# Reordering the hand-over from gated attention to the quantised feed-forward, with the lower rows normalised on ScalarE

### What is the reference?

```python
x = x + xattn(layernorm(x), ctx, ctx)          # focused linear attention over 4 x 4096 context rows
# gated cumulative attention
qkv = layernorm(x) @ W_qkv.T + b_qkv;  q, k, v = split(qkv)
g = sigmoid(layernorm(x) @ W_gate.T + b_gate)
x = x + q * cumsum(k * v, axis=1) * g
# feed-forward with NVFP4 fake quantisation: blocks of 16, an fp8 scale for each block, fp4 values
h = fake_quant(layernorm(x))
hidden = silu(h @ fake_quant(gate_w).T) * (h @ fake_quant(up_w).T)
x = x + fake_quant(hidden) @ fake_quant(down_w).T
```

### What was edited?

In ScalarE's list the lower half's normalisation is added (`normalise(3, x_hat3)`), and the two helper passes of each half, the weight copies, the table load and `rows_oct(1)` change places. In TensorE's list the two halves of gate tile 6 are put together, the weight transposes and running sums move behind gate tiles 6 and 7, and the transposes of the upper rows move ahead of `gate_up(4)` and `gate_up(5)`. In VectorE's list the lower half's normalisation is taken out, its block scales and scaling move behind `gate_tile(6)` and `run(5)`, its codes move behind `gate_tile(7)`, and the upper half's codes move from behind the first chunk's block maxima to among the first four `hidden` calls. The other lines move unchanged.

```diff
--- before.py
+++ after.py
@@ -680,29 +680,30 @@
             rstd_guess(3)
             act.preload_act_table_set(SIGMOID)
             gate_tile(5)
+            normalise(3, x_hat3)
             weight_oct(0, 0)
             weight_oct(0, 1)
+            gate_tile(6)
+            weight_oct(1, 0)
             spread_fp8(3, x_fp4[:, 0:T * D // 2], blk_fp8[:, 0:P // 2])
-            weight_oct(1, 0)
             weight_oct(1, 1)
-            gate_tile(6)
+            gate_tile(7)
+            act.preload_act_table_set(NAT_LOG_EXP)
             half_step(3, slice(0, T * D // 2))
             weight_oct(2, 0)
             weight_oct(2, 1)
-            gate_tile(7)
             rows_oct(0)
-            act.preload_act_table_set(NAT_LOG_EXP)
             rstd_guess(4)
             act.preload_act_table_set(SILU)
             silu_half(0)
             silu_half(1)
+            spread_fp8(4, x_fp4[:, T * D // 2:T * D], blk_fp8[:, P // 2:P])
+            half_step(4, slice(T * D // 2, T * D))
             silu_half(2)
-            spread_fp8(4, x_fp4[:, T * D // 2:T * D], blk_fp8[:, P // 2:P])
             silu_half(3)
-            half_step(4, slice(T * D // 2, T * D))
+            rows_oct(1)
             silu_half(4)
             silu_half(5)
-            rows_oct(1)
             for c in range(CHUNKS):
                 more = c + 1 < CHUNKS
                 spread_fp8(5 + c, hid_fp4, blk_fp8[:, :])
@@ -991,22 +992,23 @@
             pe.wait_ge(quad_in_sbuf, LAST_QUAD)
             weight_oct(0, 0)
             weight_oct(0, 1)
-            gate_half(6, 0)
+            gate_tile(6)
+            running(5)
             weight_oct(1, 0)
             weight_oct(1, 1)
-            gate_half(6, 1)
-            running(5)
+            gate_tile(7)
+            running(6)
             weight_oct(2, 0)
             weight_oct(2, 1)
-            gate_tile(7)
-            running(6)
+            running(7)
             rows_oct(0)
-            running(7)
-            pe.wait_ge(gate_read, T - 1)
+            pe.wait_ge(gate_read, T)
             pe.wait_ge(oct_in_sbuf, FFN_OCTS + 1)
-            for i in range(6):
+            for i in range(4):
                 gate_up(i)
             rows_oct(1)
+            gate_up(4)
+            gate_up(5)
             pe.wait_ge(oct_in_sbuf, FFN_OCTS + 2)
             for c in range(CHUNKS):
                 for i in range(4 * c + 6, min(4 * c + 10, 4 * CHUNKS)):
@@ -1383,11 +1385,6 @@
             half_rows = [flat(x_hat3)[:, part] for part in halves]
             half_blocks = [slice(h * P // 2, (h + 1) * P // 2) for h in range(2)]
             lower, upper = halves
-
-            def normalise_rows(tiles):
-                for t in range(T)[tiles]:
-                    step(dve.tensor_scalar(x_hat3[:, t, :], xs[:, t, :], mv[:, t, 0:1], rstd[:, t:t + 1],
-                                           ALU.subtract, ALU.mult))
 
             def row_block_scales(h):
 
@@ -1433,32 +1430,38 @@
             gate_tile(4)
             run(3)
             mean_variance(3)
-            refine(3)
-            normalise_rows(LOWER)
+            refine_for_act(3)
             gate_tile(5)
-            settle()
-            row_block_scales(0)
-            scale_to_fp4(half_rows[0], blk_rcp[:, half_blocks[0]], lower)
             run(4)
             gate_tile(6)
             run(5)
+            dve.wait_ge(x_hat_ready, 2 * T + T // 2)
+            row_block_scales(0)
+            scale_to_fp4(half_rows[0], blk_rcp[:, half_blocks[0]], lower)
+            gate_tile(7)
             cut_to_code(3, lower)
             settle()
             clip_q(lower)
             settle()
             times_fp8(3, x_fp4, x_fp4_ready, lower)
-            gate_tile(7)
             run(6)
             run(7)
             mean_variance(4)
             refine(4)
-            normalise_rows(UPPER)
-            hidden(0)
-            hidden(1)
+            for t in range(T // 2, T):
+                step(dve.tensor_scalar(x_hat3[:, t, :], xs[:, t, :], mv[:, t, 0:1], rstd[:, t:t + 1],
+                                       ALU.subtract, ALU.mult))
             settle()
             row_block_scales(1)
+            hidden(0)
             scale_to_fp4(half_rows[1], blk_rcp[:, half_blocks[1]], upper)
+            hidden(1)
+            cut_to_code(4, upper)
             hidden(2)
+            settle()
+            clip_q(upper)
+            settle()
+            times_fp8(4, x_fp4, x_fp4_ready, upper)
             hidden(3)
 
             def finish_rows(c):
@@ -1475,11 +1478,7 @@
                 block_max(hid[c % 2], amax[:, :])
 
             chunk_max(0)
-            cut_to_code(4, upper)
             settle()
-            clip_q(upper)
-            settle()
-            times_fp8(4, x_fp4, x_fp4_ready, upper)
             limit_blocks(1)
             settle()
             magic_of_blocks(blk_scale[:, :], blk_magic[:, :])
```

### What did one profiled run look like?

How to read it: one execution, slowest core, us unless ns; L and a number is a source line. 1 busy time by engine, 2 the same in 40 slices (tenths; PEclk the granted TensorE clock), 3 DMA queues, 4 the chain that set the end, 5 groups by cost and what they waited for, 6 DMA issues and landing times.

```text
span 497.1 us, 6004 instructions
## 1 busy us (share of the span) xinstructions
PE 393.6 (79%) x1877; PEld 305.7 (61%) x1880; DVE 452.5 (91%) x775; ACT 357.6 (72%) x937; POOL 16.2 (3%) x32
## 2 busy tenths in 40 slices
PE   2997758999998798798798798477899799455564
PEld 1875546888787687687687687366674345113233
DVE  4698979999999999999999999999988687989983
ACT  2569678999879779779779779746359466556642
POOL 4001420000000000000000000000000000000000
PEclk9998797999999999999999999787999999757757
DMA  7942000221122022022022020220200000000001
GB/s 239 360 163 85 0 2 0 86 84 47 40 86 73 13 84 71 16 84 67 19 86 64 21 86 17 70 84 0 86 0 0 1 1 1 1 0 0 22 21 42
DMA packets 27102, 27.65 MB, mean 56 GB/s; under 512 B 1216, under 2 KB 26816, under 8 KB 27072
## 3 DMA queue, kind: packets, MB, share of 16 engines
q1 hardware_dynamic: 26704, 27.27, 17.3%
q0 software_dynamic: 224, 0.01, 0.0%
q10 hardware_dynamic: 144, 0.00, 0.0%
HBM read 26.22 MB, written 1.05 MB: 55 GB/s over the span
## 4 chain that ended last, share of the span: by engine, by line
DVE 70%; PE 20%; ACT 6%; issue 3%; DMA 1%; SPq 0%; ACTq 0%
DVE focus_words L1177 7%; DVE mask L1235 7%; DVE focus_words L1163 6%; PE bank L764 5%; PE bank L904 5%; DVE merge L1211 3%; DVE sorted L1193 3%; DVE sorted L1194 3%; DVE level L1186 3%; DVE level L1187 3%; DVE sorted L1107 3%; PE bank L732 2%; PE bank L941 2%; DVE amax L1076 2%; DVE sorted L1199 2%
## 5 line engine op out<-in xcount | busy, mean ns | idle before, releaser
L764 PE MATMUL bank<-WkT,rows_T 128*128 128x256 f32 x512 | 125.8, 396 | 24.1 <-ACT rows_T L422 24.1
L870 PE MATMUL bank<-ctx_words,focus_words 128*128 128x257 f32 x512 | 120.4, 395 | 29.1 <-ACT focus_words L511 29.1
L870 PEld LDWEIGHTS bank<-ctx_words,focus_words 128*128 128x128 f32 x512 | 102.5, 203 | 43.8 <-ACT focus_words L511 31.9
L764 PEld LDWEIGHTS bank<-WkT,rows_T 128*128 128x128 f32 x512 | 98.3, 198 | 41.0 <-ACT rows_T L422 28.2
L511 ACT ACTIVATE focus_words<-focus_words,row_scale 128x256 f32<-128x256 f32 x136 | 56.2, 503 | 34.4 <-DVE row_scale L1179 34.4
L500 ACT ACTIVATE focus_words<-focus_words,shift,ff 128x256 f32<-128x256 f32 x136 | 79.8, 588 | 0.6
L422 ACT ACTIVATE rows_T<-bank 128x512 f32<-128x512 f32 x78 | 43.4, 600 | 22.2 <-PE bank L732 22.2
L467 ACT ACTIVATE focus_words<-bank 128x256 f32<-128x256 f32 x136 | 50.3, 385 | 7.0 <-PE bank L764 5.8
L1163 DVE SCALAR_TENSOR_TENSOR focus_words<-focus_words,key_and,key_xor 128x2048 int32<-128x2048 int32 x17 | 39.9, 2345 | 2.8 <-ACT focus_words L467 2.8
L1235 DVE TENSOR_TENSOR mask<-focus_words,fifth 128x2048 bf16<-128x2048 f32 x17 | 38.8, 2284 | 0.1
L1177 DVE TENSOR_TENSOR focus_words<-focus_words,mask 128x2048 f32<-128x2048 f32 x17 | 38.1, 2241 | 0.0
(11 more groups left out here) (188 smaller groups left out, 598.8 us busy)
## 6 DMA issues: line engine op xcount, KB each, us to landing
ctx_words<-in_ctx_dram SPq DMA_DIRECT2D x32, 512.0 KB, 3.9
ctx_words<-in_L_ffn_gate_w_dram SPq DMA_DIRECT2D x2, 1024.0 KB, 7.6
ctx_words<-in_L_ffn_up_w_dram SPq DMA_DIRECT2D x2, 1024.0 KB, 8.7
xs<-in_x_dram SPq DMA_DIRECT2D x4, 256.0 KB, 5.0
ctx_words<-in_L_ffn_down_w_dram SPq DMA_DIRECT2D x2, 512.0 KB, 9.5
ctx_words<-in_L_ffn_down_w_dram SPq DMA_DIRECT2D x1, 1024.0 KB, 4.9
out_dram<-xs SPq DMA_DIRECT2D x4, 256.0 KB, 2.1
focus_words<-in_L_attn_W_qkv_dram SPq DMA_DIRECT2D x1, 768.0 KB, 8.3
```

The costliest lines, as they stand in the source:

```text
L764: ins = pe.matmul(proj_bank[m][:, t * D:(t + 1) * D], rows_T[:, m % 2, 2 * t + k, :], WT[:, k, :], start=(k == 0), stop=(k == KT - 1))
L870: ins = pe.matmul(sum_bank[k][:, 0:GW], heads_half(expo[slot][:, t, :], k), ctx_ring[:, s, t, :], start=(s == 0 and t == 0), stop=(s == PE ...
```

### How fast was the old version?

| what | before |
|---|---|
| median of 3 runs | 499.09 us (498.85 to 499.66) |
| the profiled execution | 498.85 us, span 497.1 us |
| VectorE (DVE) busy | 452.5 us, 91% of the span |
| TensorE (PE) busy | 393.6 us, 79% |
| ScalarE (ACT) busy | 357.6 us, 72% |
| chain that ended last, by engine | DVE 70%; PE 20%; ACT 6%; issue 3% |
| 406 to 424 us: busy | PE 17.71, DVE 13.88, ACT 12.68 us; granted clock 1.00 |
| 424 to 441 us: busy | PE 7.85, DVE 15.95, ACT 9.71 us; granted clock 0.63 |

### What was expected?

VectorE was taken as the bound. Codes 2.8 us later and upper-half waits of some 0.5 us were summed as 499.1 + 3.2 = 502.3 us, less a little for overlapping waits: 502.1 us, range 499.9 to 504.0.

### What happened to the run time?

New time over old: 1.0079, so slower.

The changed kernel took 501.81 us (median of 22 runs, 499.57 to 503.37), the one before 497.12 us (22 runs, 495.07 to 499.88). The ratio is 1.0079, 95% interval 1.0062 to 1.0094: slower by about 3.9 us (0.0079 of 497.12). The two medians lie 4.69 us apart, at the upper edge of that interval, and the two means 3.85 us: most runs of the kernel before lie in three groups, near 495.5, 497 and 499.3 us, and its median falls into the middle one.

The account below looks back on a forecast made before the run.

Parts of the forecast that it names:

- The saved normalisation on VectorE brings nothing, since VectorE would have waited for tile 5 anyway: Lower rows on VectorE: the four normalisations taken off (1.38 us) lay where it would have waited for tile 5 anyway.
- The rival of the prediction: Tiles 6 and 7 come 0.9 us earlier, 1.38 us of normalisation lay on the path: 498.0 us; chance of faster 0.09.
- Tile 6 comes about 0.9 us sooner on TensorE: TensorE, gate tile 6: the change brings it forward by about 0.9 us from 413.8 us.
- VectorE idles from 410.0 to 413.5 us, then runs the scale chain, and its codes end 2.8 us later: Lower rows on VectorE: idle for tile 6, 4.4 us scale chain until 420.0, codes 422.7 to 424.3, 2.8 us later.
- The upper half's codes among the hidden tiles cost some 0.5 us: Stretch before the first hidden chunk's scaling: the upper codes wait for the half step and SiLU, some 0.5 us.
- Waits overlap, so a little comes off: Whole sum: a little taken off 502.3 us for overlapping waits, giving 502.1 us.
- The part behind keeps its length: From the first hidden chunk's scaling on: the 57 us behind it keep their length.

### Why was the prediction right, and where its size was off?

The measured time, 501.81 us against 497.12 us for the kernel before, is a loss of 3.9 us by the ratio (1.0079, 1.0062 to 1.0094) and of 4.7 us between the medians. The prediction added up 3.2 us, took a little off for waits that overlap, and named 502.1 us, 3.0 above the 499.09 us of the three runs that it started from.

That it came within 0.3 us of the measured time is in part luck. Over 22 runs the kernel before took 497.12 us, so the start was 2.0 us too high, and the rise was too small by 0.9 us (by the ratio) to 1.7 us (by the medians). The direction and the path are what the runs bear out. They are judged below on the changed stretch, from the statistics of the lower rows to the scaling of the first hidden chunk: 35.70 us before and 39.35 us changed, so 3.65 us more in the profiled executions.

The main cause is the place of the lower rows' quantisation chain. The block scales and the scaling moved behind gate tile 6 on VectorE, and the codes moved behind gate tile 7 and behind ScalarE's table load and half step. With that chain alone put back, on both engines, the kernel took 497.72 us (ratio to before 1.0013, 0.9990 to 1.0036), and the changed stretch became 2.48 us shorter, out of its loss of 3.65 us. Before, TensorE set the pace up to tile 7 (busy for 19.20 of 19.49 us), and the chain lay in VectorE's waits. Changed, the pace is set by tile 6, then the chain on VectorE and ScalarE by turns, and TensorE waits 2.70 us for a copy of ScalarE's.

- **"The saved normalisation on VectorE brings nothing, since VectorE would have waited for tile 5 anyway": right.** Its 1.38 us, and a wait of 0.36 us behind them, became a wait of 1.58 us. With the normalisation alone moved to ScalarE the kernel took 497.08 us (ratio 1.0003, 0.9973 to 1.0032), and the stretch grew by 0.60 us, because the weight copies on ScalarE started later and held TensorE's transposes. The rival of the prediction, that these 1.38 us lay on the path and the time falls by 1.1 us, is out.
- **"Tile 6 comes about 0.9 us sooner on TensorE": right in size, 0.85 us.** In the changed kernel VectorE starts on tile 6 9.07 us behind the lower statistics, against 9.92 before, and everything in the chain hangs on that start, so by the timeline the loss would be larger without it. With the lower chain put back the upper rows' statistics are there 0.86 us sooner than before. TensorE's new order alone was not run.
- **"VectorE idles from 410.0 to 413.5 us, then runs the scale chain, and its codes end 2.8 us later": right.** The wait was 3.84 us, the codes' first instruction stood 18.18 us behind the lower statistics (predicted 422.7 less 404.63, or 18.1), the codes were done and the sums of tiles 6 and 7 began 2.84 us later, and so did the upper statistics.
- **What the prediction did not separate: which of the waits carries the price.** With VectorE's scales alone put back ahead of tile 6 the kernel took 500.27 us, only 0.47 us less in the stretch: the 3.84 us of idle time ahead of tile 6 were gone, and 3.86 us stood ahead of tile 7. With the table load alone put behind the half step it took 499.86 us, 1.07 us less. Only both sides of the chain together, scales and codes on VectorE and spread and half step on ScalarE, gave 2.48 us. The waits stand in series, each behind the other engine's list.
- **"The upper half's codes among the hidden tiles cost some 0.5 us": the mechanism right, the size too small.** It measured 0.81 us. The new waits for the half step and the SiLU are 0.46 and 0.15 us, and VectorE was busy 0.18 us longer in the window (15.37 against 15.19 us). With this part of the change alone the kernel took 498.70 us (ratio 1.0023, 0.9997 to 1.0048), and the stretch grew by 0.80 us. This is the term that was too small. The prediction's own 2.8 and 0.5 make 3.3 and not 3.2.
- **"Waits overlap, so a little comes off" (0.2 us): not borne out.** The measured parts, 2.84 and 0.81 us, add up to the whole 3.65 us.
- **"The part behind keeps its length": nearly.** From the scaling of the first hidden chunk to that of the last it took 42.14 us against 42.54, at a granted clock of 0.73 against 0.66.

The parts left over when the lower chain is put back, +1.17 us, are the upper half's 0.81 us and another 0.36 us: a wait of 1.52 us where there was 0.30, less the 0.86 us by which the upper statistics come sooner. The wait is there since the guess of the root stands behind the copies of the last weight and of the lower rows in ScalarE's list. That place was read from the timeline; no kernel with the guess ahead of those copies was tried.

The Trainium skill, page "ScalarE: Activation LUTs", section "What ACT_TABLE_LOAD costs", has a load at about 1283 ns plus about 1380 ns of drain, some 2.66 us for a switch to another set. The trace agrees with the load (1.28 us), but ahead of the half step no drain is to be seen: the k copy of tile 7 ends at 418.75 us, the load runs from 418.76 to 420.04, and the half step starts at 420.05. Here the measurement decides: 1.30 us from the copy's end to the half step's start.

The same section of the Trainium skill has an activation at 186 ns and 0.833 ns for each element, 93 ns more for each pointer operand, and 93 ns of overlap between neighbours. The four normalisations have a pointer for the scale and one for the bias, and 256 elements in each partition: an estimate from that page is 4 x 585 less 3 x 93 ns, about 2.06 us. The trace agrees, with 2.06 us.

### What carries over to other kernels?

The engine with the largest busy share of the whole span need not be the limit of a stretch: here VectorE had 91% of the span, and TensorE set the pace up to tile 7. Work that fills a wait of another engine's making costs nothing, and moving it behind the end of that wait makes the idle time and the work add up; before a chain is moved, look at which wait it was filling. A chain that goes back and forth between two engines (scales, spread and half step, codes) had to be moved on both lists at once: with VectorE's scales alone moved back, the wait only turned up at the next tile, and 3.84 us of idle time were worth 0.47 us. Bringing one engine's result forward, here TensorE's tiles by 0.86 us, pays only as far as no other engine's list has something ahead of the use: with the chain put back, a wait of 1.52 us behind ScalarE's copies, where there was 0.30, took more than the lead.

### What did the runs show of the hardware that was not expected?

The stretch behind the changed one, from the scaling of the first hidden chunk to that of the last, has nearly the same lists in every kernel here, and yet took 40.98 to 42.54 us in the profiled executions. The mean granted clock of TensorE in that stretch, told in shares of full speed, was 0.75 in the shortest (the kernel before with the normalisation alone moved) and 0.66 in the longest (the kernel before); full speed is 2.4 GHz, and the lower level is 1.2 GHz. The order is not strict: 0.80 went with 41.72 us, in the changed kernel with the table load behind the half step, and 0.72 with 41.57 us, in the kernel before with the upper half's part of the change. The windows of the shortest and of the one at 0.80 (length, busy us and instructions of PE, PEld, DVE, ACT and POOL, granted clock, DMA share, GB/s):

```profile
438.67:479.65 40.98, 24.71 (x133) 12.83 (x136) 37.77 (x57) 25.27 (x26) 0.00 (x0) 0.75 0.04 13
```

```profile
443.68:485.40 41.72, 23.74 (x134) 12.27 (x136) 37.82 (x56) 24.57 (x26) 0.00 (x0) 0.80 0.04 13
```

In the kernel before the same window is 42.54 us long, with TensorE busy for 26.17 us in it against 24.71 us in the shortest. VectorE's busy time in it is the same to 0.1 us in all of them (37.77 to 37.86 us), so the difference is waiting, and by the clock beside it TensorE's level may be the reason; no run separates that.

Whole executions differ in the same way. The 31 runs of the kernel before that stood beside four of the experiments, by the mean granted clock of each: nine at 0.933 to 0.937 took 495.39 to 496.13 us, ten at 0.921 took 496.76 to 497.98, twelve at 0.914 to 0.918 took 499.00 to 500.00. One kernel's time thus ranges over 4.6 us, and goes with that clock. At the one value that both kernels often have, 0.921, the ten runs have a mean of 497.25 us and eleven of the changed kernel 500.14 us, 2.9 us apart; they were not all taken side by side.

A difference of 1.5 us in a stretch that was not changed is larger than several of the effects studied, which is why the distances between marks were read beside the times: the stretch to the first hidden chunk repeated to 0.01 us where its list was the same (17.02 us in the changed kernel, with the upper half alone, and with the lower scales alone put back).
